# Attention and convolution over gathered tokens: two tiles of queries to a context, and another order of units

## The edit

Units of tiles 0 and 1, and of tiles 2 and 3, now alternate pair by pair of heads, and the two units of a pair share one context: 256 columns of queries to a matmul instead of 128, one reciprocal, one spread of the reciprocals and one normalisation, which writes to SBUF. GpSimd subtracts the high parts from the contexts of tiles 0 to 3, and from the attended rows of tile 4. Tile 0's convolution goes from TensorE to VectorE. VectorE makes the copy of the fifth tile's probabilities that ScalarE made. Of tile 4's convolution TensorE takes 320 columns instead of 256. Tables that place output rows, convolution steps, additions and stores change with that.

```diff
-TENSOR_TILES, POOL_TILES = (0, 2, 4), (7,)
-MEANS_AT, WO_AT, TAPS_AT, ATTENDED_AT = (0, 1), (3, 4), 5, {0: 7, 2: 15}
-OUTPUT_AT = (5, 5, 6, 6), (10, 10, 11, 11), (13, 13, 14, 14), (17, 17, 17, 17)
-ADD_AT = 7, 12, 15, 18
+TENSOR_TILES, POOL_TILES = (2, 4), (7,)
+LAST_GROUPS = (NT - 1) * PAIRS // 2
+CONTEXTS = LAST_GROUPS + PAIRS
+FIRST_COLUMN = 192
+MEANS_AT, WO_AT, MEAN_AT, TAPS_AT, ATTENDED_AT = (0, 1), (3, 4), (4, 5), 6, UNITS - 2
+OUTPUT_AT = (7, (6, 8, 9, 10)), (7, (11, 11, 12, 12)), (7, (13, 15, 17, 18)), (5, (17, 17, 17, 18))
+ADD_AT = 11, 13
 TAP_ORDER = (PAD,) + tuple(range(PAD))
-CONV_STEPS = [(j, tap) for tap in TAP_ORDER for j in (5, 6)] + [(j, tap) for j in (1, 3, 4) for tap in TAP_ORDER]
-CONV_BY = 6 * ((0, 0),) + ((1, 2), (2, 4), (5, 6), (7, 9), (11, 12), (14, 16), (16, 17), (18, 19), (20, 21), (21, 22),
-                           (22, 23), (24, 24), (26, 27), (28, 30))
-CONV_TAIL = 31, 32
-EXTRAS = [(j, None) for j in (0, 5, 6, 1, 7, 2)] + [(7, tap) for tap in range(PAD)] + [(3, None), (4, None)]
-SPREAD_AT = 5, 10, 14
+CONV_STEPS = ([(j, tap) for tap in TAP_ORDER for j in (5, 6)] + [(0, tap) for tap in TAP_ORDER]
+              + [(j, tap) for j in (1, 3, 4) for tap in TAP_ORDER])
+CONV_BY = 7 * ((0, 0),) + ((0, 2), (2, 5), (5, 9), (9, 12), (14, 16), (17, 20), (20, 24), (24, 26), (28, 30), (31, 32),
+                           (32, 32), (32, 33), (33, 36))
+CONV_TAIL = 38, 40
+EXTRAS = [(j, None) for j in (5, 6, 7, 0, 1, 2, 3, 4)] + [(7, tap) for tap in range(PAD)]
+EXTRAS_BY = 0, 0, 2, 8, 10, 12, 15, 15
+SPREAD_AT = 9, 12
 MADE = [(j, tap) for j, tap in EXTRAS if j < NT or tap is not None]
 PRODUCTS = 3
-MADE_BY = 5 * (0,) + (2, 3, 4, 5, 6, 7, 8, 9, 10, 11, 12) + 4 * (12,)
-STORES = 0, 7, 5, 6, 1, 2, 3, 4
+MADE_BY = 7 * (0,) + (2, 3, 5, 6, 7, 8, 9, 10, 11, 12) + 3 * (12,)
+STORES, STORED_BEHIND = (0, 1, 2, 3, 4), {6: (7, 5, 6)}
...
 def unit(n):
-    return divmod(n, PAIRS)
+    if joint(n):
+        return NT - 1, n - (NT - 1) * PAIRS
+    return 2 * (n // (2 * PAIRS)) + n % 2, n % (2 * PAIRS) // 2
...
+def group_of(n):
+    return n // 2 if not joint(n) else LAST_GROUPS + n - (NT - 1) * PAIRS
+def units_of(u):
+    return [2 * u, 2 * u + 1] if u < LAST_GROUPS else [(NT - 1) * PAIRS + u - LAST_GROUPS]
+def ends_group(n):
+    return units_of(group_of(n))[-1] == n
...
+def spot(n):
+    return group_of(n) % 2, 0 if joint(n) else n % 2
...
-    return D // 2 if j == NT - 1 else 0
+    return FIRST_COLUMN if j == NT - 1 else 0
...
-                        (("Q", 0, 0), (N_BANK,)), (("Q", 0, 1), (4,)), (("Q", 1, 0), (5,))]
-        beside = {0: [(("Q", 1, 1), (O_BANK,)), (("V", 0, 0), (N_BANK,)), (("V", 0, 1), (4,))],
-                  1: [(("Q", 2, 0), (N_BANK,)), (("Q", 2, 1), (O_BANK,)), (("V", 1, 0), (N_BANK,)),
-                      (("V", 1, 1), (4,))],
-                  2: [(("Q", 3, 0), (N_BANK,)), (("Q", 3, 1), (4,)), (("V", 2, 0), (N_BANK,)), (("V", 2, 1), (5,)),
-                      (("MEAN",), (N_BANK,))],
-                  3: [(("V", 3, 0), (4,)), (("V", 3, 1), (5,)), (("F",), (4,))],
-                  4: [(("MB",), (N_BANK,))],
-                  8: [(("C", 0, 0), (N_BANK,))], 9: [(("C", 0, 1), None)],
-                  16: [(("C", 2, 0), (N_BANK,)), (("C", 2, 1), None)]}
-        for t, units in enumerate(OUTPUT_AT):
+                        (("Q", 0, 0), (N_BANK,)), (("Q", 0, 1), (4,))]
+        beside = {0: [(("Q", 1, 0), (5,)), (("Q", 1, 1), (O_BANK,))],
+                  1: [(("V", 0, 0), (N_BANK,)), (("V", 0, 1), (O_BANK,)), (("Q", 2, 0), (4,))],
+                  2: [(("Q", 2, 1), (N_BANK,)), (("V", 1, 0), (5,)), (("V", 1, 1), (N_BANK,))],
+                  3: [(("Q", 3, 0), (4,)), (("Q", 3, 1), (5,)), (("MEAN",), (N_BANK,))],
+                  4: [(("F",), (4,)), (("V", 2, 0), (5,)), (("V", 2, 1), (4,))],
+                  5: [(("V", 3, 0), (4,)), (("V", 3, 1), (5,)), (("MB",), (N_BANK,))],
+                  19: [(("C", 2, 0), (X_PAIR + 1,))]}
+        for t, (bank, units) in enumerate(OUTPUT_AT):
             for p, n in enumerate(units):
-                beside[n] = beside.get(n, []) + [(("W", t, p), (N_BANK,) if p == 0 else None)]
+                beside[n] = beside.get(n, []) + [(("W", t, p), (bank,) if p == 0 else None)]
...
-            if n > 1:
-                row += [(("O", n - 2), (O_BANK,))]
+            if n > 1 and ends_group(n - 2):
+                row += [(("O", group_of(n - 2)), (O_BANK,))]
             if n:
                 row += self._probabilities(n - 1)
+            if n and joint(n) and ends_group(n - 1):
+                row += [(("R", group_of(n - 1)), (O_BANK,))]
             row += beside.get(n, [])
-            if n:
-                row += [(("R", n - 1), (O_BANK,))]
+            if n and not joint(n) and ends_group(n - 1):
+                row += [(("R", group_of(n - 1)), (O_BANK,))]
             for key, regions in row:
                 self._add(key, regions)
             self.units.append([key for key, _ in row])
-        n = UNITS - 1
-        for key, regions in [(("O", n - 1), (O_BANK,)), (("PA", n), (X_PAIR,)), (("R", n), (1,)),
...
+        r.ctx_hi = sb("ctx_hi", [P, NT - 1, PAIRS, P], F32R)
+        r.ctx_lo = m.wq_lo[:].rearrange("p t (a q) -> p t a q", q=P)
         r.last_queries = sb("last_queries", [P, PAIRS, 2, P], F32R)
         r.mask_row = sb("mask_row", [P, SHORT])
-        r.neg_max, r.sums, r.recip = sb("neg_max", [P, 2, 2]), sb("sums", [P, 2, 2]), sb("recip", [P, 2, 2])
-        r.spread = sb("spread", [P, P])
...
-    def context(n):
+    def spread(u):
+        s = claim(("R", u))
+        pe.wait_ge(m.inverted, u + 1)
+        for n in units_of(u):
+            i, tile = spot(n)
+            cols = slice((2 + tile) * P, (3 + tile) * P)
...
+    def context(u):
+        n = units_of(u)[-1]
...
-            turned = r.turned[:, :, i * P:(i + 1) * P] if i < NT - 1 else r.fifth[:, n % 2, :, :]
             for hh in range(2):
                 heads = slice(hh * DK, (hh + 1) * DK)
                 if joint(n):
-                    probs, out = turned[rows, 0, heads], s[heads, 0:DK]
+                    out, probs = s[heads, 0:DK], (r.turned[rows, n % 2, 0, i * P + hh * DK:i * P + (hh + 1) * DK]
+                                                  if i < NT - 1 else r.fifth[rows, u % 2, 0, 0, heads])
                 else:
-                    probs, out = turned[rows, hh, :], s[heads, 0:P]
+                    out, probs = s[heads, 0:2 * P], (r.turned[rows, :, hh, i * P:(i + 1) * P]
+                                                     if i < NT - 1 else r.fifth[rows, u % 2, :, hh, :])
                 last = nc.tensor.matmul(out, r.v[rows, p, i * P + hh * DK:i * P + (hh + 1) * DK], probs,
                                         start=i == 0, stop=i == NT - 1)
-        made(last, ("O", n))
+        made(last, ("O", u))
...
-    last = UNITS - 1
-    context(last - 1)
-    turn_fifth(last).then_inc(m.made["X"], 1)
-    turn_probabilities(("PA", last))
-    spread(last)
-    output_rows(NT - 1, [0, 1, 2])
-    context(last)
-    output_rows(NT - 1, [3])
+    turn_fifth(UNITS - 1).then_inc(m.made["X"], 1)
+    turn_probabilities(("PA", UNITS - 1))
+    context(CONTEXTS - 2)
+    spread(CONTEXTS - 1)
+    output_rows(NT - 1, [0, 1])
+    context(CONTEXTS - 1)
+    convolve_part(2, 1)
+    output_rows(NT - 1, [2, 3])
...
     def probabilities(n):
+        i, tile = spot(n)
         for hh in range(1 if joint(n) else 2):
             act.wait_ge(m.maxima_taken, exps_to(n) if joint(n) else exps_to(n) - 1 + hh)
             s = m.pairs[order.pair(n) + hh]
             nc.scalar.activation(r.prob[:, n % 2, hh, :].rearrange("p (a k) -> p a k", a=2), s[:, :, 0:HALF], ACT.Exp,
                                  bias=r.neg_max[:, n % 2, hh:hh + 1], scale=-1.0,
-                                 accum_out=r.sums[:, n % 2, hh:hh + 1]).then_inc(m.exps, 1)
-            if n and hh == 0:
-                copy_fifth(n - 1)
+                                 accum_out=r.sums[:, i, tile, hh:hh + 1]).then_inc(m.exps, 1)
     def copy_turned(key):
-        taken(nc.scalar.activation(r.turned[:, 1 if key[0] == "PV" else 0, :], made(key), ACT.Copy), key)
-    def copy_fifth(n):
-        heads = slice(0, 1 if joint(n) else 2)
-        nc.scalar.activation(r.fifth[0:DK, n % 2, heads, :], m.pairs[order.pair(n + 1)][0:DK, heads, FIFTH:BANK],
-                             ACT.Copy).then_inc(m.fifth_taken, 1)
-    def high_of_context(n):
-        t, p = unit(n)
-        nq = DK if joint(n) else P
-        if t > 1 and p == 0:
-            act.wait_ge(m.made["W"], order.done(("W", t - 2)))
-        act.wait_ge(m.normalised, n + 1)
-        o = m.banks[order.banks["O", n][0]]
-        nc.scalar.activation(r.ctx_hi[:, t % 2, p, 0:nq], o[:, 0:nq], ACT.Copy).then_inc(m.ctx_high, 1)
+        taken(nc.scalar.activation(r.turned[:, key[1] % 2, 1 if key[0] == "PV" else 0, :], made(key), ACT.Copy),
+              key)
+    def high_of_context(u):
```

(227 more changed lines are left out.)

## What the kernel has to compute

```python
def attention(x, mask, Wq, Wo):              # x: (8, 512, 1024), mask: (8, 1024) of 0 and 1
    q = transpose(x) @ Wq.T                  # 8 heads of 64; q serves as queries, keys and values
    scores = (1 / sqrt(64)) * einsum('bhqd,bhkd->bhqk', qh, qh)
    logits = (scores * mask_of_key + (1.0 - mask_of_key) * -1e30) * mask_of_query
    ctx = einsum('bhqk,bhkd->bhqd', softmax(logits), qh)
    return transpose(ctx @ Wo.T)
x = x + attention(x, cond, Wq, Wo)
x = x + depthwise_causal_conv(x, cond[:, None, :])   # 8 taps along the 512 channels, one filter per token
```

## Where the time went without the edit

| what | value |
|---|---|
| time, median of 3 runs | 175.32 us (174.4 to 175.38) |
| the profiled execution's own time | 173.84 us |
| its span on core 0, the slowest | 172.1 us |
| spans of the 8 cores | 168.6 to 172.1 us |
| granted TensorE clock on core 0, mean | 0.917 |
| PE busy | 144.0 us (84%) |
| DVE busy | 101.0 us (59%) |
| ACT busy | 91.3 us (53%) |
| POOL busy | 42.0 us (24%) |
| maxima, custom DVE operation, line 1585 | x36, 780 ns each |
| exponentials, ACT, line 1413 | x36, 736 ns each |

### Its profile

One profiled execution on the slowest core, in us unless ns is written; L12 is line 12 of the kernel. 1 busy time (PEld: TensorE's weight loads), 2 busy tenths in 40 slices (PEclk: granted clock), 3 DMA queues, 4 the chain that ended last, 5 costly groups with the idle time before them and its releaser, 6 DMA issues.

```text
span 172.1 us, 3294 instructions; the slowest of 8 cores (168.6 to 172.1 us)
## 1 busy us (share of the span) xinstructions
PE 144.0 (84%) x1214; PEld 109.9 (64%) x1214; DVE 101.0 (59%) x287; ACT 91.3 (53%) x228; POOL 42.0 (24%) x47
## 2 busy tenths in 40 slices
PE   0895999999996989987999999899989994788510
PEld 0463998879465768755777776677767774476410
DVE  6985444381143455698957878677653537743560
ACT  3144229896137257976939677886794512420100
POOL 6271000000002815690221122212246030002010
PEclk9999699999998589999999999999999996557995
DMA  2665899400000510000000000000004130001001
GB/s 59 190 179 127 219 257 321 184 4 2 0 0 4 143 43 4 0 0 4 2 0 4 0 0 4 0 0 6 2 0 184 64 122 2 0 0 65 0 13 65
DMA packets 3575, 9.76 MB, mean 57 GB/s; under 512 B 480, under 2 KB 480, under 8 KB 3552
## 3 DMA queue, kind: packets, MB, share of 16 engines
q1 hardware_dynamic: 2272, 5.25, 10.6%
q0 software_dynamic: 1280, 4.23, 7.9%
HBM read 7.38 MB, written 2.10 MB: 55 GB/s over the span
## 4 chain that ended last, share of the span: by engine, by line
PE 59%; DVE 18%; ACT 12%; issue 4%; DMA 3%; POOL 1%; POOLq 0%; DVEq 0%
PE bank L1286 12%; PE pair L1174 10%; PE bank L1299 8%; PE pair L1233 7%; ACT prob_short L1413 6%; DVE weights_then_rows L1641 5%; PE bank L1318 4%; PE bank L1263 3%; PE pair L1198 3%; DMA xg<-x_rows,token_at 3%; DVE pair L1585 3%; PE bank L1198 3%; PE pair L1228 2%; PE bank L1328 2%; DVE choice L297 2%
## 5 line engine op out<-in xcount | busy, mean ns | idle before, releaser
L1413 ACT ACTIVATE prob_short<-pair,neg_max_short 128x576 f32<-128x576 f32 x36 | 26.5, 736 | 35.7 <-DVE neg_max_short L1585 35.6
L1585 DVE CUSTOM_DVE_ANT_0 pair<-pair,mask_row_short 128x576 f32<-128x576 f32 x36 | 26.7, 780 | 16.5 <-PE pair L1233 13.1
L1174 PE MATMUL pair<-ident,prob_short 128*128 128x128 f32 (+1 forms) x180 | 29.4, 294 | 0.0
L1641 DVE SCALAR_TENSOR_TENSOR weights_then_rows<-xg,weights_then_rows 128x512 f32<-128x512 f32 (+1 forms) x35 | 23.8, 693 | 0.4
L1286 PE MATMUL bank<-turned_short,v_short 128*64 128x128 f32 (+1 forms) x304 | 21.3, 288 | 2.8 <-DVE spread_short L1594 2.8
L1174 PEld LDWEIGHTS pair<-ident,prob_short 128*128 128x128 f32 (+1 forms) x180 | 19.3, 142 | 6.4 <-issue 6.0
L1286 PEld LDWEIGHTS bank<-turned_short,v_short 128*64 128x64 f32 x304 | 16.8, 150 | 6.4 <-DVE spread_short L1594 3.6
L1420 ACT ACTIVATE turned_short<-pair 128x512 f32<-128x512 f32 x36 | 19.5, 592 | 1.2 <-PE pair L1174 1.2
L272 POOL DMA_INDIRECT xg<-x_rows,token_at x8 | 8.1, 1012 | 46.7 <-DVE token_at L305 45.2
L1233 PE MATMUL pair<-q_parts_short 64*128 64x288 f32 x192 | 17.7, 319 | 0.4 <-DVE q_parts_short L1560 0.4
L1752 POOL TENSOR_TENSOR weights_then_rows<-weights_then_rows,x_by_channel 128x512 f32<-128x512 f32 x7 | 9.0, 1279 | 30.8 <-ACT x_by_channel L1475 30.8
(11 more groups left out here) (137 smaller groups left out, 243.8 us busy)
## 6 DMA issues: line engine op xcount, KB each, us to landing
x_by_channel<-x SPq DMA_DIRECT2D x2, 1024.0 KB, 9.0
weights_then_rows<-wqT SPq DMA_DIRECT2D x1, 1024.0 KB
weights_then_rows<-woT SPq DMA_DIRECT2D x1, 1024.0 KB, 13.4
wo_by_row<-wo SPq DMA_DIRECT2D x1, 1024.0 KB, 15.6
xg<-x_rows,token_at POOLq DMA_INDIRECT x8, 4.2
out<-weights_then_rows,token_at POOLq DMA_INDIRECT x8
mask<-maskT SPq DMA_DIRECT2D x1, 4.0 KB, 2.0
```

The costliest lines, as they stand in the source:

```text
L1174: return nc.tensor.matmul(out, rows, m.ident[:], start=True, stop=True, is_transpose=True)
L1413: nc.scalar.activation(r.prob[:, n % 2, hh, :].rearrange("p (a k) -> p a k", a=2), s[:, :, 0:HALF], ACT.Exp, bias=r.neg_max[:, n % 2, hh:h ...
L1585: nc.vector.tensor_tensor_reduce(s, s, r.mask_row[:].rearrange("p (a k) -> p a k", a=2), -SCALE, BIG, ALU.add, ALU.min, r.neg_max[:, n % 2 ...
L1641: ins = nc.vector.scalar_tensor_tensor(y, m.xg[:, j, tap:tap + cols], m.xg[:, j, PAD + D + tap:PAD + D + tap + 1], y, ALU.mult, ALU.add)
```

## A guess before measuring

TensorE was taken to bound the middle until VectorE's queue takes over. Minus 3.4 (tile 0's convolution), minus 2.5 (merged contexts), plus 3 (VectorE's pace), minus 0.7 (last chain): about minus 3.6 us, to 171.7 us, range 168.0 to 176.0.

## Measured

Change in run time: +8.5%.

The changed kernel took 190.62 us (median of 4 runs, 188.65 to 191.51), beside 175.35 us before: a ratio of 1.085, 95% interval 1.074 to 1.097. The forecast of 171.7 us had the sign wrong. The profiled execution took 190.55 us; its span on core 0, the slowest, is 188.8 us. Some executions of a kernel fall into a slower state; the medians include them and the ratios leave them out, so the two need not agree to the last per cent.

What follows compares the result with a forecast made beforehand.

Steps and rivals of the forecast that it cites:

- TensorE bounds the old kernel in the middle, and work taken from it is a gain: From 100 to 120 us TensorE is busy 19.2 of 20 us; work leaving it shortens the kernel until VectorE's queue takes over.
- Merged contexts save 0.3 us a pair: Contexts shared by two units: half the instructions save 0.3 us for each of eight pairs, about 2.5 us.
- VectorE gains some 4 us of work; its pace takes back 3 of the 6 us: Bunched steps in units 8 to 15: VectorE about 5 us a unit against TensorE's 4.5, losing about half of TensorE's 6.
- GpSimd's subtractions are slower but have slack.: Low parts moved from VectorE to GpSimd: slower there, but with slack; no time added for them.
- The rival of the forecast: Units 8 to 16: late maxima idle TensorE, half a microsecond or more a unit beyond the saving; 178 us, slower 0.13.
- 0.7 us less in the last chain.: At the end, 64 fewer columns of convolution take perhaps 0.7 us from VectorE's last chain.

## Review

### Why the prediction was wrong

The main cause of the 15 us is that the change moved GpSimd's additions onto VectorE's convolution steps, in runs. GpSimd now waits for each context's high part before a stretch of additions, so up to six of them come together, right where VectorE has its steps. The two slow each other down: four steps took 5.81 us instead of 2.8. Maxima and reciprocals queue behind them, TensorE stands idle for up to 2.7 us at a time, and its clock then drops from 2.4 to 1.2 GHz for over 5 us of work. With the additions cut to one column and everything else as changed, the kernel took 173.4 us instead of 190.6. The same cut in the old kernel gave 173.6 us, a ratio of 0.998 to the full old kernel. With all work in place and only the additions moved ahead of the contexts' low parts, it took 180.4 us. That the meeting itself is what slows the steps was shown in the old kernel: with nine of its additions held back in pairs beside the steps, and nothing of the change in it, two steps took 3.39 us beside two additions and 1.41 us alone.

Another part is plain waiting for the sums, which both edits of the additions also relieved: VectorE waits 2.0 us once for the first of them, and ScalarE 3.9 us in all with exponentials behind it in its queue. How the 17.2 us (190.6 to 173.4) divide between meetings and these waits was not isolated.

- **TensorE bounds the old kernel in the middle, and work taken from it is a gain.** The bound was right: it was busy 19.2 of 20 us there. The work did leave: with the additions on one column TensorE was busy 137 us instead of 144. But the time of that kernel, 173.4 us, equals the old kernel's 173.6 with the same cut.
- **Merged contexts save 0.3 us a pair.** Right in size. At the full clock one shared context took 2.46 us (104.37 to the next stage at 106.83, with TensorE kept busy), against twice 1.4. At the half clock it took 4.0 us, so that two such contexts ate the eight savings.
- **VectorE gains some 4 us of work; its pace takes back 3 of the 6 us.** This is the step that failed. It priced each step at the old kernel's 744 ns, measured where steps and additions hardly met. In the changed kernel the 28 full-width steps from 84 to 156 us took 1045 ns, and VectorE's total rose by 13.4 us. Of this some 8.4 us are the slowing alone, an estimate from 35 full-width steps at 985 ns instead of 744. Even with the additions on one column it took back more than half: six units in the middle took 36.8 us, beside 31.9 in the old kernel with the same cut, so that the whole saving went there and 5 us with it. Other stretches made up for that. Which of VectorE's operations these 5 us come from was not isolated.
- **"GpSimd's subtractions are slower but have slack."** GpSimd's own time had slack; but the blocking wait in front of each subtraction bunched the additions behind it. The diff shows this: the additions moved from a plain loop into a loop that first waits for a context. The page before showed nothing of it, as GpSimd's idle time there cost nothing.
- **The rival of the forecast**, that bunched steps delay each maxima and TensorE idles in every unit, had the right form, but put the time at 178 us. It lacked both multipliers, steps at up to twice their time and the halved clock. Keeping TensorE busy with idle products in those waits, with the steps as slow as before (917 ns), brought 190.6 down to 184.2 us. The effects overlap, so 17.2 and 6.4 us are not to be added.
- **0.7 us less in the last chain.** Wrong too: seven steps on 192 columns took 4.00 us where seven on 256 took 3.61. One of the seven makes the whole difference:

```profile
177.40 1.28 DVE L1692 SCALAR_TENSOR_TENSOR weights_then_rows<-xg,weights_then_rows 128x192 f32<-128x192 f32 x1
...
177.55 0.90 POOL L1798 TENSOR_TENSOR rows_lo_late<-xg,rows_hi_late 128x327 fp32r<-128x327 f32 x1
```

The other six took 0.42 us each, where 256 columns took 0.49, so the 64 columns less were worth about 0.5 us. The long one, 1.28 us, lies over GpSimd's subtraction of tile 4's high part, which the change moved there. The first of the seven began during GpSimd's store (from 176.55 us) and took 0.42 us like the others.

That part of the tile 0 move which is load alone was not isolated: with its eight steps cut to one column the kernel took 184.4 us, but they still took part of VectorE's time, and their meetings shrank as well. Nor was the fifth tile's copy put back on ScalarE by itself.

### What to carry to other kernels

Price an operation that moves by what will run beside it, not by its mean in the old trace: here a VectorE operation that reads two tensors from SBUF, while GpSimd works on SBUF, took about twice its time. When a blocking wait enters an engine's list, ask what the work behind it will now coincide with; putting the additions ahead of that wait was worth 10 us here. And an idle stretch of the matmul engine cost more than its own length here: count the slower work behind it.

### What the runs showed of the hardware

Steps on 512 columns that read both operands from SBUF took 0.73 to 0.75 us alone and 1.6 to 1.8 us where GpSimd's work covered them, and tile 7's additions went from 1.28 to as much as 1.74 us. With tile 0's steps cut to one column, three of them took 0.71 us in a row and four beside GpSimd's work 3.24 us: such a step waits, it doesn't merely share. The maxima, which read one operand from PSUM, kept their 774 ns, beside additions too. Reading only one operand from SBUF did not spare the casts: two of them, SBUF to SBUF, took 0.47 us alone and 1.25 us beside the additions.

```profile
89.27 0.47 DVE L1602 CAST last_queries_short<-q_parts_short 64x128 fp32r<-64x128 f32 x2
...
104.01 1.25 DVE L1602 CAST last_queries_short<-q_parts_short 64x128 fp32r<-64x128 f32 x2
```

The Trainium skill, "SBUF — State Buffer", section "SBUF: two separate sides", calls the port pair of the two engines "an **exclusive lock**, not a bandwidth split", for VectorE operations with two SBUF inputs against GpSimd ones that read SBUF. The trace agrees in kind. In size the measurement decides: in the old kernel with additions held back, two steps and two additions, 1.41 and about 2.56 us alone, were through in 3.56 us (92.63 to 96.19) and not in 3.97, so about a tenth of it still overlapped.

TensorE's granted clock, 1.00 until it had idled from 99.3 to 102.0 us, was 0.50 from 104 to 108 us under full work, and 1.00 again from 110 us. With idle products in such waits it was 1.00 from 84 to 156 us, against 0.81. The Trainium skill, "TensorE: Matmul & The Clock Gate", Part 1, says that the throttled state is the default and activity releases it. These rows agree: the clock fell after idling and came back under work.
